# Shared double banks for maxima and scores, joint exponentials, and a bank of their own for side work, in a two-layer transformer kernel

**Profiler page.** One profiled execution on the slowest core, in us unless ns is written; L12 is line 12 of the kernel. 1 busy time (PEld: TensorE's weight loads), 2 busy tenths in 40 slices (PEclk: granted clock), 3 DMA queues, 4 the chain that ended last, 5 costly groups with the idle time before them and its releaser, 6 DMA issues.

```text
span 1095.7 us, 22215 instructions
## 1 busy us (share of the span) xinstructions
PE 961.4 (88%) x8536; PEld 366.3 (33%) x8536; DVE 736.6 (67%) x875; ACT 716.4 (65%) x1341; POOL 251.6 (23%) x424
## 2 busy tenths in 40 slices
PE   4689878988998989999887998999899988999996
PEld 2323323322332323333322333323233222445544
DVE  5669977776798868888865788889889910211302
ACT  2146685767787787988767777888779888222221
POOL 7136413330231202222331343211120011000000
PEclk9579999988999989999988999999999989999999
DMA  7552200200010000210100011000000000000000
GB/s 228 137 192 89 74 15 17 73 16 1 16 60 16 1 16 1 75 31 17 46 15 16 17 59 31 16 17 2 2 2 2 2 2 1 1 0 1 19 1 20
DMA packets 33672, 36.91 MB, mean 34 GB/s; under 512 B 3616, under 2 KB 31392, under 8 KB 33440
## 3 DMA queue, kind: packets, MB, share of 16 engines
q1 hardware_dynamic: 31744, 28.59, 9.0%
q10 hardware_dynamic: 1824, 6.89, 1.8%
HBM read 21.44 MB, written 13.63 MB: 32 GB/s over the span
## 4 chain that ended last, share of the span: by engine, by line
PE 65%; ACT 9%; issue 9%; DVE 7%; DMA 4%; SPq 3%; POOL 3%; ACTq 0%; POOLq 0%; DVEq 0%
PE OT L740 18%; PE ST L714 13%; PE MX L672 11%; PE ST L835 10%; ACT work L906 8%; DVE maxp L1034 4%; DMA Q<-mrow 3%; SPq L460 2%; PE MX L678 2%; PE ST L788 2%; PE ST L762 1%; PE ST L784 1%; PE ST L819 1%; POOL X L515 1%; PE MX L845 1%
## 5 line engine op out<-in xcount | busy, mean ns | idle before, releaser
L1034 DVE TENSOR_REDUCE maxp<-MX 128x2 f32<-128x1024 f32 (+2 forms) x576 | 648.7, 1161 | 157.1 <-PE MX L672 81.9
L906 ACT ACTIVATE work<-ST 128x512 f32<-128x512 f32 (+1 forms) x1152 | 597.8, 571 | 214.2 <-PE ST L714 194.9
L740 PE MATMUL OT<-work,V 128*9 128x256 f32 (+3 forms) x3832 | 330.4, 422 | 5.8 <-ACT O L899 5.3
L714 PE MATMUL ST<-Q,KK 51*128 51x512 bf16 (+3 forms) x1280 | 224.7, 359 | 71.0 <-ACT work L906 55.3
L672 PE MATMUL MX<-KK,Q 48*128 48x512 bf16 (+3 forms) x1280 | 233.3, 367 | 31.3 <-DVE maxp L1034 15.4
L672 PEld LDWEIGHTS MX<-KK,Q 48*128 48x128 bf16 x1280 | 62.9, 94 | 286.8 <-issue 159.4
L583 POOL TENSOR_SCALAR_AFFINE_SELECT work<-work 128x512 f32<-128x512 f32 x128 | 80.0, 638 | 245.7 <-ACT work L906 243.2
L714 PEld LDWEIGHTS ST<-Q,KK 51*128 51x128 bf16 x1280 | 72.3, 94 | 154.2 <-ACT work L906 119.4
L835 PE MATMUL ST<-work,W 128*128 128x512 f32 x256 | 110.5, 592 | 0.0
L740 PEld LDWEIGHTS OT<-work,V 128*9 128x9 f32 x3832 | 62.7, 89 | 128.0 <-issue 104.3
L506 POOL TENSOR_SCALAR veps<-mean_var 128x4 f32<-128x4 f32 x16 | 3.7, 228 | 295.3 <-DVE mean_var L1049 295.3
(11 more groups left out here) (118 smaller groups left out, 616.0 us busy)
## 6 DMA issues: line engine op xcount, KB each, us to landing
Q<-q_all SPq DMA_DIRECT2D x64, 96.0 KB, 2.7
KK<-k_all SPq DMA_DIRECT2D x64, 96.0 KB, 2.8
W<-pack ACTq DMA_DIRECT2D x1, 3658.0 KB, 17.7
k_all<-parts SPq DMA_DIRECT2D x8, 384.0 KB, 2.9
q_all<-parts SPq DMA_DIRECT2D x8, 384.0 KB, 3.3
k_all<-parts SPq DMA_DIRECT2D x8, 256.0 KB, 3.2
q_all<-parts SPq DMA_DIRECT2D x8, 256.0 KB, 3.3
Q<-mrow SPq DMA_DIRECT2D x128, 3.0 KB
```

The lines of the kernel that those rows point to most:

```text
L714: mm = pe.matmul(ST[:, BANK[t, 2 * a + h], col:col + CH - t0], KK[rows, a, g, tile * P:(tile + 1) * P], Q[rows, f % QR, a, t0:CH], start=T ...
L740: mm = pe.matmul(OT[32 * j:32 * j + HD + 1, n0:high], V[L][:, tile, 4 * g + j, :], probs[:, t % SLOTS, j, col + n0 - t0:col + high - t0], ...
L906: act.activation(probs[:, t % SLOTS, j, 0:WIDTH[t]], ST[:, BANK[t, j], 0:WIDTH[t]], ACT.Exp).then_inc(s_exp, 1)
L1034: dve.reduce_max(maxp[:, f % QR, k, 4 * i:4 * i + 4].rearrange("p (a h) -> p h a", h=2)[:, :, a0:a0 + heads], MX[:, 2 * (n % 2):2 * (n % 2 ...
```

**Timings so far.**

- time, three runs: 1092.54, 1095.02, 1096.9 us (median 1095.02)
- profiled execution: 1097.41 us, span 1095.7 us
- PE busy: 961.4 us (88%)
- DVE busy: 736.6 us (67%)
- ACT busy: 716.4 us (65%)
- POOL busy: 251.6 us (23%)
- mean granted TensorE clock: 0.952 of full speed

**Computes.**

```python
def attention(x):                                    # both layers, cut
    q, k, v = split(x @ Wq), split(x @ Wk), split(x @ Wv)     # layer 0: + biases, rope
    scores = einsum('bhqd,bhkd->bhqk', q, k) / sqrt(8)
    weights = softmax(where(causal, scores, -inf))
    return merge(einsum('bhqk,bhkd->bhqd', weights, v)) @ Wo + bo

x = layernorm(x + attention0(x))
x = layernorm(x + gelu(x @ w1 + b1) @ w2 + b2)
x = layernorm(x + attention1(x))
h = silu(x @ w1.T * s1) * (x @ w2.T * s2)
h = gelu(gelu(h @ h1.T * sh1) @ h2.T * sh2)
out = layernorm(x + h @ w3.T * s3)
```

**Modification.**

`ST` and `MX` give way to `SM`, three places of two banks that maxima and scores take in turn, in TensorE's program order, and `BG`, one bank for all items; `OT` stays. A unit (a pair of maxima, or the scores of a half step) waits until the unit three before it has been read. One exponential reads both banks of a scores unit. The turned maxima become items, made 4 steps ahead of their phase instead of 2, and the maxima are due 5 steps ahead instead of 3. Sums go in two halves in every step. The projections of chunks 2 and 3 of layer 0 leave the steps and are made up front, with eight products on ones ahead of them. The normalisation in the steps moves from GpSimd to VectorE, two steps behind its item. The first loads and stores are reordered.

```diff
-LEAD = 3
+LEAD = 5
-ROWS_AT = {START[f] - 2: f for f in range(1, NF)}
+ROWS_AT = {START[f] - LEAD + 1: f for f in range(2, NF)}
...
-    for c in (2, 3):
-        items += lay(project_chain(c), 2, taken)
...
+NORM_AT = {AT["wo", L, c, 0] + 2: ("wo", L, c) for kind, L, c in LN if kind == "wo"}
+NORM_AT.update({AT["w2", L, c, TPC - 1] + 2: ("w2", L, c) for kind, L, c in LN if kind == "w2"})
...
-USE, BANK, HELD = bank_plan()
+def units():
+    order = [("max", n) for n in range(PATH[0])]
     for t in range(NS):
         for a in range(2):
+            order += [("max", n) for n in range(PATH[2 * t + a], PATH[2 * t + a + 1])] + [("scores", 2 * t + a)]
+    return order
+UNITS = units()
+PLACE = {what: k % 3 for k, what in enumerate(UNITS)}
+HELD = {what: UNITS[k - 3] for k, what in enumerate(UNITS) if k >= 3}
...
-        ST = psum("ST", [P, 3, 512])
-        MX = psum("MX", [P, 4, 512])
+        SM = psum("SM", [P, 3, 2, 512])
         OT = psum("OT", [P, 512])
+        BG = psum("BG", [P, 512])
...
@@ sync
             store_first(1)
-            for f in range(QUADS, QR):
-                load(f)
             place_max(0)
+            load(QUADS)
+            load(QUADS + 1)
+            store_first(2)
+            place_max(1)
...
@@ tensor
+            def let_go(what):
+                if what in HELD:
+                    kind, n = HELD[what]
+                    if kind == "max":
+                        pe.wait_ge(s_red, n + 1)
+                    else:
+                        pe.wait_ge(s_exp, n + 1)
...
                 scores(t, 0)
-                if t in ROWS_AT:
-                    max_rows(ROWS_AT[t])
                 if t in ITEM:
                     item(ITEM[t])
-                elif t >= LAG:
+                if t >= LAG:
                     sums(t - LAG, 0)
                 for n in range(PATH[2 * t + 1], PATH[2 * t + 2]):
                     max_pair(n)
                 scores(t, 1)
                 if t >= LAG:
-                    sums(t - LAG, None if t in ITEM else 1)
...
-            project_first(0)
-            project_first(1)
+            pe.wait_ge(s_warm, 1)
+            for k in range(8):
+                pe.matmul(OT[:, :], parts[:, 0, 0, 0, 0:P], parts[:, 0, 0, 0, :], start=True, stop=True)
+            for c in range(NC):
+                project_first(c)
...
@@ scalar
             def exps(t, a):
-                for j in (2 * a, 2 * a + 1):
-                    act.wait_ge(s_st, USE[t, j] + 1)
-                    if t >= SLOTS:
-                        act.wait_ge(s_pv, t - SLOTS + 1)
-                    act.activation(probs[:, t % SLOTS, j, 0:WIDTH[t]], ST[:, BANK[t, j], 0:WIDTH[t]],
-                                   ACT.Exp).then_inc(s_exp, 1)
+                act.wait_ge(s_st, 2 * (2 * t + a) + 2)
+                if t >= SLOTS:
+                    act.wait_ge(s_pv, t - SLOTS + 1)
+                act.activation(probs[:, t % SLOTS, 2 * a:2 * a + 2, 0:WIDTH[t]],
+                               SM[:, PLACE["scores", 2 * t + a], :, 0:WIDTH[t]], ACT.Exp).then_inc(s_exp, 1)
...
@@ vector
+                if t in NORM_AT:
+                    kind, L, c = NORM_AT[t]
+                    normalise(LN[kind, L, c], c)
```

More of the change, by code:

```diff
@@ L130, in background @@
     taken, items = set(), []
-    for c in (2, 3):
-        items += lay(project_chain(c), 2, taken)
     for c in range(NC):
-        items += lay(output_chain(0, c) + mlp_chain(c), max(START[phase(0, c, 3) + 1] + LAG + 1, items[-1][0] + 1), taken)
+        items += lay(output_chain(0, c) + mlp_chain(c), max(START[phase(0, c, 3) + 1] + LAG + 1, items[-1][0] + 1 if items else 0), taken)
     for c in range(NC - 1):
         items += lay(output_chain(1, c), max(START[phase(1, c, 3) + 1] + LAG + 1, items[-1][0] + 1), taken)
-    return items
+    return sorted(items + [(t, ("rows", 0, f, 0)) for t, f in ROWS_AT.items()])
 ITEMS = background()
@@ L149, in tenancies @@
     of, n = {}, 0
-    for what in [what for _, what in ITEMS] + LAST_CHAIN:
+    for what in [("rows", 0, f, 0) for f in range(2)] + [what for _, what in ITEMS] + LAST_CHAIN:
         of[what] = n
@@ L168 @@
 SPLIT_AT, STORE_AT = {}, {}
-for n in range(2, 2 * NC):
-    end = AT[("ks", 0, n, 0) if n < NC else ("k", 1, n - NC, 0)]
+for n in range(NC - 1, 2 * NC):
+    end = AT["k", 1, n - NC, 0] if n >= NC else -1
     for k, part in enumerate(("one", "rest", "two", "three")):
@@ L205 @@
 NEGATE_AT = [min(t for t in range(NS + 1) if PATH[2 * t] >= MAX_END[f]) for f in range(NF)]
[L208 to L232, removed]
+def units():
+    order = [("max", n) for n in range(PATH[0])]
     for t in range(NS):
         for a in range(2):
-            for j in (2 * a, 2 * a + 1):
[L236 to L246, removed]
-USE, BANK, HELD = bank_plan()
-NUSE = len(USE)
-USED = [USE[t, 0] for t in range(NS)] + [NUSE]
+            order += [("max", n) for n in range(PATH[2 * t + a], PATH[2 * t + a + 1])] + [("scores", 2 * t + a)]
[3 more added lines that the diff above has]
+HELD = {what: UNITS[k - 3] for k, what in enumerate(UNITS) if k >= 3}
 TAIL = [("gate", 0), ("turn", 0), ("turn", 1), ("gate", 1), ("turn", 2), ("turn", 3), ("h1", 0), ("tattn", 0), ("wo", 0),
@@ L321, in program @@
         mhalf = sb("mhalf", [P, TPC])
-        ST = psum("ST", [P, 3, 512])
-        MX = psum("MX", [P, 4, 512])
+        SM = psum("SM", [P, 3, 2, 512])
         OT = psum("OT", [P, 512])
-        lead_bank = [MX[:, 0, :], MX[:, 1, :], MX[:, 2, :], MX[:, 3, :], ST[:, 0, :],
-                     ST[:, 1, :], ST[:, 2, :], OT[:, :], ST[:, 0, :], ST[:, 1, :]]
-        half = [ST[:, 0, :], ST[:, 1, :], ST[:, 2, :], MX[:, 2, :]]
+        BG = psum("BG", [P, 512])
+        b0, b1, b2, b3, b4, b5 = [SM[:, k // 2, k % 2, :] for k in range(6)]
+        lead_bank = [b0, b1, b2, b3, b4] + [b5, BG[:, :], OT[:, :], b4, b5] + [b0, b1, b2, b3, b4] + \
+            [b5, BG[:, :], OT[:, :], b4, b5]
+        lead_free = [0, 0, 0, 0, 0] + [0, 0, 0, 5, 6] + [1, 2, 3, 4, 9] + [10, 7, 8, 15, 16]
+        half = [b0, b1, b2, b3]
         def spare(what):
-            if what in LAST_CHAIN:
-                return OT[:, :] if LAST_CHAIN.index(what) % 2 else MX[:, 3, :]
-            return ST[:, 2, :]
+            return OT[:, :] if what in LAST_CHAIN and LAST_CHAIN.index(what) % 2 else BG[:, :]
         def angle(c, f):
@@ L455, in place_max @@
             def place_max(f):
-                sp.wait_ge(s_exp, USE["rows", f] + 1)
+                sp.wait_ge(s_bgr, TENANT["rows", 0, f, 0] + 1)
                 for j in range(4):
@@ L565, in negate @@
                 if f >= QR:
-                    pool.wait_ge(s_st, USE["rows", f - QR] + 1)
+                    pool.wait_ge(s_bgp, TENANT["rows", 0, f - QR, 0] + 1)
                 nm = nmax[:, f % QR, :, :]
@@ L588, in item @@
                 what = (kind, L, c, i)
-                if L == 0 and kind in ("qs", "ks"):
-                    add_turned(c, 0 if kind == "qs" else 1, s_bgr, TENANT[what] + 1)
-                elif kind == "turn" and i == 0:
+                if kind == "turn" and i == 0:
                     add_bias("wo", L, c, "bo1" if L else "bo")
                 elif kind == "wo":
-                    normalise("wo", L, c)
-                    if L == 0:
-                        add_bias("w2", L, c, "b2")
+                    powers(LN["wo", L, c])
+                elif kind == "w1" and i == 0:
+                    add_bias("w2", L, c, "b2")
                 elif kind == "w2" and i == TPC - 1:
-                    normalise("w2", L, c)
+                    powers(LN["w2", L, c])
             pool.wait_ge(s_wv, 16)
@@ L605, in _ @@
             pool.tensor_copy(ident_sw[:, :], swapped[:, 0, :]).then_inc(s_c16, 1)
-            add_turned(1, 1, s_lead, 7)
-            add_turned(1, 0, s_lead, 9)
+            for n in (1, 2):
+                for order, x in enumerate((1, 0)):
+                    add_turned(n, x, s_lead, 5 * n + 2 * order + 2)
+                for order, x in enumerate((1, 0)):
+                    first_rest(n, x, order)
+                for order, x in enumerate((1, 0)):
+                    first_three(n, x, order)
+            negate(0)
             for order, x in enumerate((1, 0)):
[L609 to L612, removed]
+                add_turned(3, x, s_lead, 15 + 2 * order + 2)
             negate(1)
@@ L637, in project_first @@
                 xt = XT[:, c * CH:(c + 1) * CH]
-                for k, name in enumerate(("Wk", "Wks", "Wq", "Wqs")):
-                    if c == 0 and k == 0:
-                        pe.wait_ge(s_wk, 32)
+                if c == 0:
+                    pe.wait_ge(s_wk, 32)
+                elif c == 1:
+                    pe.wait_ge(s_xin, 16)
+                else:
+                    pe.wait_ge(s_xin2, 16)
+                for k, name in enumerate(("Wk", "Wks", "Wq", "Wqs", "Wv")):
                     if c == 0 and k == 2:
                         pe.wait_ge(s_scaled, 1)
[L643 to L655, removed]
```

(136 more changed lines are left out.)

45 lines of the change are left out of this document (19 added, 26 removed).

**Effect.** The edit cost 2.3% of the run time.

The changed kernel takes 1120.34 us (median of four runs, 1116.07 to 1121.86) against 1094.38 us for the kernel before; the ratio is 1.0228, with a 95% interval of 1.0201 to 1.0255. The forecast was 1055 us, in a range of 1020 to 1092 us: wrong in direction. The profiled execution is the shortest of the four (1116.07 us, span 1114.3 us), so the two traces differ by 18.6 us where the medians differ by 26 us.

The account below looks back on a forecast made before the run. The prediction saw TensorE and VectorE close together in the steps, with TensorE's waiting as what could go. It summed 1095 - 45 - 8 + 10 + 5 = 1057 us and predicted 1055 us, between 1020 and 1092.

Parts of the forecast that it names:

- The term for the halves: Sums in every step: two halves cost 0.12 us more, about 15 us over some 150 groups, entered as 10 us.
- The term for the waits: TensorE in the steps: 45 of 55 us waiting for exponentials go; reductions holding scores, plus normalisation on VectorE, cost 5 us.
- The lead-in: Start of the kernel: projections of chunks 2 and 3 moved there, with earlier first row maxima, gain 8 us.
- Behind the last maxima: Exponential-bound stretch behind 850 us: one joint exponential replaces two of 595 ns and shortens it, gain within the 45 us.
- The way to end slower: Scores tied to VectorE: 0.1 us more per unit over 576 units eats 53 us, about 1110 us; slower given 0.11.

**Why the prediction was wrong.**

**The main cause of the measured outcome** is one line of the change: in steps with an item (a side product, such as a projection or a turning), the first half of the sums now stands between the item and the step's second maxima. With both halves put behind the second scores, and nothing else altered, the changed kernel took 1094.79 us instead of 1120.34 us; with the sums undivided there, 1093.66 us; and that part alone, put into the kernel before, took it from 1093.77 to 1116.93 us. The place costs in two ways. Some 10 us, by an estimate from the traces, are TensorE's own: two halves that stand apart take 1.10 us per step, and two side by side, or undivided sums, 0.98 us. Another 13 us are longer waits of TensorE for VectorE's reductions, 80.6 us in all against 67.5 us with both halves late. At a step read in the trace, the second maxima came 0.56 us later behind the half, VectorE ran dry for 0.71 us instead of 0.16 us, and the next scores waited 0.34 us for the late reduction. That explains why the kernel became slower; why the forecast gain did not come is told under the waits below.

**The term for the halves.** The forecast put two halves at 0.12 us more than undivided sums, over some 150 groups at about 15 us (0.12 times 150 is 18), and counted 10 us of that. It asked what the half takes on TensorE and not what stands behind it, so the 13 us of waits are missing. TensorE's own part, some 10 us, came out as forecast, but by luck, since the rows were read wrongly: one product leaves two records there, so a half takes 0.55 us, from the start of one group to the next, and not 0.32 us, the undivided sums 0.98 us and not 0.53 us, and there were 76 such groups of 512 columns and not 152. Nor is this cost one of more products: side by side behind the second scores, the two halves cost nothing that could be measured (1094.79 us, against 1093.66 us undivided).

**The term for the waits.** This is the step that failed most. The forecast took 45 us off for scores that no longer wait for an exponential, and added 5 us for scores tied to reductions and for the normalisation. Measured, TensorE's waits for exponentials and reductions together rose, from 70.7 to 94.8 us. Those for exponentials did go: of 55.3 us, 14.2 us were left, and waits as long as those (3.4 to 3.9 us each; up to 4.3 us before) were in the 55.3 us from the start, so they were probably never to be had. But TensorE now waits 80.6 us for VectorE's reductions instead of 15.4 us, 67.7 us of it at the scores. With three places taken in turn, scores that follow the next maxima sit in the place of the maxima before, so they wait for a reduction of 1.22 us with about 1.1 us of other work to cover it. Item-free phases show what it costs: 36.5 us became 39.5 us over 30 half steps. With the reductions cut to a quarter of the columns the changed kernel took 1000.14 us and the kernel before 1088.34 us: the gain exists, 88 us of it, and VectorE's reductions held it back. The forecast saw this tie and held that a reduction takes about as long as TensorE's half step; the item-free phases and the 67.7 us say that it is worth much more than 5 us. How much of it the longer VectorE work by the normalisation has (12.3 us more busy time) was not tried.

On the Trainium skill, page "VectorE: DVE Perf Modes", section "Rules for kernel authors": for a `tensor_reduce` on the hot path the page says to expect 1x, calls it VectorE's slowest operation and advises to consider restructuring. The runs here give its price, 1220 ns for 1024 columns and 423 ns for 256, or 1.04 ns a column; that it is the slowest operation no run here shows.

**The lead-in** was put at 8 us of gain. In the two traces the end of the first chunk comes 5.3 us earlier, at 99.1 for 104.4 us, but that is not shown to be the change's: in the trace of the kernel before with its sums in halves, which has the old lead-in, it comes at 100.7 us. **Behind the last maxima** the forecast counted its gain within the 45 us; the last two phases took 59.8 us instead of 69.2 us, 9.4 us less. It took 850 us for the end of the reductions; in the kernel before 26 of them start after that, the last at 880.8 us.

**Not foreseen:** the last quad of layer 0 took 47.3 us instead of 37.4 us. Neither the halves nor the reductions explain it: it took 46.7 us with both halves behind the second scores and 45.7 us with the reductions cut to a quarter. Two waits of maxima for loaded keys and queries, 8.0 us together, lie in it. Before the first, the earlier due date draws the maxima two steps ahead, up to a load that is issued no earlier. The second, 3.97 us, comes from the order on SyncE: the next load, at 534.10 us, now stands behind a set of row maxima that could go only at 531.30 us:

```profile
531.30 2.69 SPq L427 DMA_DIRECT2D Q<-mrow  x4
534.10 0.35 SPq L417 DMA_DIRECT2D Q<-q_all  x1
```

In the kernel before, the same load went at 514.67 us, ahead of that set (519.99 us), and the maxima of the same step did not wait for it. On the other side the waits of scores for row maxima, 14.4 us before, are gone from the list. Neither the due date nor the order on SyncE was run alone.

So without the misplaced half the change comes out at no difference: 1094.79 and 1093.66 us against 1093.8 and 1093.3 us. By the traces, the reductions and the late loads take what the joint exponentials and the earlier row maxima give; no run weighs these one by one.

**The way to end slower** that the forecast named, scores tied to VectorE at 0.1 us per unit so that the gain is eaten, with the halves on top, at 1110 us, came nearest: its two parts are what was found. Item-free phases lost 0.1 us per half step (3.0 us over 30), and that net, with only 0.5 us of waits for exponentials to gain there. It was given 0.11, since the sum took TensorE to be the engine that bounds, although VectorE was busy 93% of the item-free phase shown and little was left there for TensorE to win.

**What to carry to other kernels.**

When two engines are both near full, the order in which one of them issues decides whether the other runs dry: in a step with extra work, issue first what feeds the second engine, and put the work that the second engine does not wait for behind it, in one piece. Sharing buffers among two consumers in strict turn lets the slower consumer hold the work of the faster one, so price each unit by the reader three places back, its duration against the work issued in between. And a wait that a change removes counts only up to the next engine's limit: cut that engine's work in a trial run in both kernels, and the difference tells what the change is worth without it.

**What the runs showed of the hardware.**

- A reduction costs by the column: 423 ns for 256 columns, 689 for 512 and 1220 for 1024 give 1.04 ns a column, and some 157 ns besides. An exponential took 604 ns for 512 columns and 1029 ns for 1024, 0.83 ns a column and 179 ns besides, so one of 1029 ns for two of 595 ns saves 161 ns a unit.
- Four products of 256 columns that stand apart took 0.55 us, from their start to the start of what follows; two such groups side by side took 0.98 us, as long as four products of 512 columns. So a group cut in two parts with other work between them took 0.12 us more.
- The changed kernel with both halves behind the second scores ran from 1086.9 to 1097.41 us, in step with the mean granted clock of the run, 0.969 to 0.954. So two traces at 0.966 and 0.954, set side by side, can differ by some 9 us without any change to the kernel.
